# Flamingo block on one core: the context's projections move from a pass ahead of attention 1 into the ring of attention 1

## The edit

Pass C is gone. Its transposes (C_t), K projections (C_k) and V projections (C_v) become pieces of attention 1's ring: the first six stand among the second unit's tiles in the head, the other pieces follow one every 2.6 steps. ScalarE takes the results of C_t and C_v out of the ring, and ScalarE and VectorE those of C_k. The stacks of the first four heads are loaded chunk by chunk behind pass A's stores, with the last chunk's behind the first unit's maxima; the first tiles wait for their own chunk. The work on the routing index, which stood between pass A's first two chunks on VectorE, is spread over its last three. The other stacks are loaded a block at a time, 0.9 steps apart. All biases come in one load and are split into parts during pass A.

```diff
+APART = 0.9
+C_PACE = 2.6
+IN_HEAD = 6
...
+            pieces = []
+            for c in range(NC):
+                pieces += [("C_t", c, 0), ("C_t", c, 1)]
+                for w in range(2):
+                    pieces += [("C_k", c, w, 0), ("C_k", c, w, 1)] + [("C_v", c, w, half) for half in range(2 if c < NC - 1 else 1)]
+            at = float(self.start[1])
+            for k, piece in enumerate(pieces):
+                if k >= IN_HEAD:
+                    self.where[int(at)][2].append(piece)
+                now = int(at) if k >= IN_HEAD else -0.994 + 0.0005 * k
+                late = 1.0 if k >= IN_HEAD else 0.0001
+                if piece[0] == "C_v":
+                    self.sp.append((now + 1.6 * late, "cv", piece[1:]))
+                elif piece[0] == "C_k" and piece[3] == 1:
+                    self.sp.append((now + 4.2 * late, "ck", piece[1:3]))
+                elif piece[0] == "C_t" and piece[2] == 1 and piece[1] < NC - 1:
+                    self.sp.append((now + 1.7 * late, "ctx", piece[1] + 1))
+                if k >= IN_HEAD:
+                    at += C_PACE
+            self.sp.append((-0.995, "first", NC - 1))
...
+            among = len(self.head)
             self.first_tiles(1)
+            for k, piece in enumerate(pieces[:IN_HEAD]):
+                self.head.insert(among + (0, 1, 8, 9, 20, 29)[k], piece)
...
-            self.sp.append((at, "kv", (a, i % NG)))
+            at = max(at, 1.5)
+            self.sp += [(at + APART * blk, "kv", (a, i % NG, blk)) for blk in range(7)]
...
+            def store_ck(c, w):
+                n = 2 * c + w
+                dst = [scr_qk[f"k{w + 2}"][i, :, c * CH:(c + 1) * CH].rearrange("(o p) q -> p o q", p=P) for i in range(3)]
+                for part, (done, v) in enumerate((("c_hi", 2 * n + 2), ("c_mid", n + 1), ("c_lo", n + 1))):
+                    sp.wait_ge(sem(done), START + v)
+                    sp.dma_start(dst[part], c_parts[part]).then_inc(sem("ck_out"), 16)
+            def store_cv(c, w, half):
+                empty(sp, PLANS[1].ring, ("C_v", c, w, half))
+                for h in range(half, 2 if c == NC - 1 else half + 1):
+                    sp.dma_start(rows_of_v(w + 1, c * CH + 2 * P * h, 2 * P), vst_c.rearrange("p r h d -> p r (h d)"))\
+                      .then_inc(sem("cv_out"), 16)
+            def load_first(c):
+                for w in range(2):
+                    sp.wait_ge(parts_out[w], START + 48 * (c + 1))
+                sp.wait_ge(v_out, START + 16 * (c + 1))
+                at = slice(c * CH, c * CH + CH)
+                for blk in range(6):
+                    for stack, name, of in ((stackK, "k1", K_PARTS), (stackQ, "q1", Q_PARTS)):
+                        sp.dma_start(stack[0][D * blk:D * blk + D, :, at],
+                                     scr_qk[name][of[blk], 0:64, at].rearrange("(h d) q -> d h q", d=D))\
+                          .then_inc(sem(f"first_in_{c}"), 16)
+                sp.dma_start(vg[0].rearrange("p k h d -> p k (h d)")[:, R * c:R * c + R, :],
+                             scr_v["v1"][at, 0:128].rearrange("(k p) n -> p k n", p=P)).then_inc(sem(f"first_in_{c}"), 16)
...
+                    load_ctx(0)
...
+                store_v(c)
+                if c > 0:
+                    load_first(c - 1)
...
+            def split_ck(c, w):
+                n = 2 * c + w
+                pool.wait_ge(sem("c_mid"), START + n + 1)
+                pool.wait_ge(sem("ck_out"), START + 48 * n)
+                pool.tensor_tensor(c_parts[2], c_rest, c_parts[1], ALU.subtract).then_inc(sem("c_lo"), 1)
...
+                def turned_ctx(c, cc):
+                    b = full(act, plan.ring, ("C_t", c, cc))
+                    n = CH if c < NC - 1 else P
+                    act.activation(xT[:, cc, 0:n], ps[:, b, 0:n], ACT.Copy).then_inc(sem("ring_act_1"), 1)
+                def high_k(c, w, oc):
+                    b = full(act, plan.ring, ("C_k", c, w, oc))
+                    n = CH if c < NC - 1 else P
+                    if (c, w, oc) == (0, 0, 0):
+                        act.wait_ge(v_out, START + 16 * NC)
+                    act.wait_ge(sem("ck_out"), START + 48 * (2 * c + w))
+                    if w == 0:
+                        act.activation(c_parts[0][:, oc, 0:n], ps[:, b, 0:n], ACT.Copy).then_inc(sem("c_hi"), 1)
+                    else:
+                        act.activation(c_parts[0][:, oc, 0:n], ps[:, b, 0:n], ACT.Identity, bias=bias_col["bk3"][:, oc:oc + 1])\
+                           .then_inc(sem("c_hi"), 1)
+                def take_v(c, w, half):
+                    b = full(act, plan.ring, ("C_v", c, w, half))
+                    nr = 2 if c < NC - 1 else 1
+                    act.wait_ge(sem("vst_c_made"), START + 2)
+                    act.wait_ge(sem("cv_out"), START + 16 * (4 * c + 2 * w + half))
+                    act.activation(vst_c[:, 0:nr, :, 0:D],
+                                   ps[:, b, 0:nr * E].rearrange("p (r h d) -> p r h d", h=H, d=D), ACT.Copy)\
+                       .then_inc(sem("ring_act_1"), 1)
+                def middle_k(c, w):
+                    n = 2 * c + w
+                    empty(act, plan.ring, ("C_k", c, w, 1))
+                    act.wait_ge(sem("ck_out"), START + 48 * n)
+                    act.activation(c_parts[1], c_rest, ACT.Copy).then_inc(sem("c_mid"), 1)
...
-                i = NC + c
-                project(i, wt["wk2"], 2, 2 * i - 1)
-                project(i, wt["wk3"], 4, 2 * i)
-                if c < NC - 1:
-                    turn_x(i + 1)
-                project_v(i, wt["wv2"], NC + 2 * c)
-                project_v(i, wt["wv3"], NC + 2 * c + 1)
...
+            def c_t(ring, c, cc):
+                pe.wait_ge(sem(f"ctx_in_{c}"), START + 16)
+                b = enter(ring, ("C_t", c, cc))
+                for r in range(tiles_in(c)):
+                    mm = pe.transpose(ps[:, b, r * P:(r + 1) * P], hb[:, r, cc * P:(cc + 1) * P], identf[:, :])
+                mm.then_inc(sem("ring_full_1"), 1)
+            def c_k(ring, c, w, oc):
+                empty(pe, ring, ("C_t", c, 1))
+                b = enter(ring, ("C_k", c, w, oc))
+                n = tiles_in(c) * P
+                for cc in range(2):
+                    mm = pe.matmul(ps[:, b, 0:n], wt[f"wk{w + 2}"][:, cc, oc * P:(oc + 1) * P], xT[:, cc, 0:n],
+                                   start=(cc == 0), stop=(cc == 1))
+                mm.then_inc(sem("ring_full_1"), 1)
+            def c_v(ring, c, w, half):
+                if (c, w, half) == (0, 1, 0):
+                    pe.wait_ge(sem("bias_made"), START + 32)
+                b = enter(ring, ("C_v", c, w, half))
+                for r in range(min(2, tiles_in(c))):
+                    dst, at = ps[:, b, r * E:(r + 1) * E], (2 * half + r) * P
+                    for cc in range(2):
+                        mm = pe.matmul(dst, xT[:, cc, at:at + P], wt[f"wv{w + 2}"][:, cc, :], start=(cc == 0),
+                                       stop=(cc == 1 and w == 0))
+                    if w == 1:
+                        mm = pe.matmul(dst, ones[:, :], bias_row["bv3"], start=False, stop=True)
+                mm.then_inc(sem("ring_full_1"), 1)
...
+                    if (a, g) == (1, 0):
+                        pe.wait_ge(sem(f"first_in_{qc}"), START + 16 * 13)
+                    else:
+                        pe.wait_ge(sem(f"kv_in_{g % 2}"), kv_count(a, g))
...
-            attend(1, ((proj_t, 16), (v_staged, 12), (sem("ones_made"), 2), (sem("staging"), N_STAGING)))
+            attend(1, ((proj_t, 2 * NC), (v_staged, NC), (sem("ones_made"), 32), (sem("staging"), N_STAGING)))
...
+            pass_a(1)
+            read_index()
+            pass_a(2)
+            for r in range(R):
+                first_entry(r)
+            pass_a(3)
+            rows_to_move()
+            def rest_k(ring, c, w, oc):
+                b = full(dve, ring, ("C_k", c, w, oc))
+                n = CH if c < NC - 1 else P
+                dve.wait_ge(sem("c_lo"), START + 2 * c + w)
+                dve.wait_ge(sem("c_hi"), START + 2 * (2 * c + w) + oc + 1)
+                if w == 0:
+                    dve.tensor_tensor(c_rest[:, oc, 0:n], ps[:, b, 0:n], c_parts[0][:, oc, 0:n], ALU.subtract)\
+                       .then_inc(freed(ring), 1)
+                else:
+                    dve.scalar_tensor_tensor(out=c_rest[:, oc, 0:n], in0=ps[:, b, 0:n], scalar=bias_col["bk3"][:, oc:oc + 1],
+                                             in1=c_parts[0][:, oc, 0:n], op0=ALU.add, op1=ALU.subtract)\
+                       .then_inc(freed(ring), 1)
```

More of the change, by code:

```diff
@@ L152, in __init__ @@
         self.order = self.head + [i for w in self.where for slot in w for i in slot] + self.tail
-        self.ring = Ring(str(run), [i for i in self.order if i[0] not in self.NO_ENTRY], (), (4, 5, 6))
+        self.ring = Ring(str(run), [i for i in self.order if i[0] not in self.NO_ENTRY], ("C_t", "C_v"), (4, 5, 6))
```

(149 more changed lines are left out.)

175 lines of the change are left out of this document (73 added, 102 removed).

## The computation

```python
x = x + tanh(g_xattn[0]) * L0_xattn(layernorm(x), ctx)     # 16 heads of 16, x is 2048 x 256
x = x + tanh(g_ffn[0]) * L0_ffn(layernorm(x))              # shared and routed experts
x = x + tanh(g_xattn[1]) * L1_xattn(layernorm(x), ctx, ctx) # 16 heads, ctx is 1601 x 256
x = x + tanh(g_ffn[1]) * L1_ffn(layernorm(x))
# L0_xattn(inputs, context):
a = mha(inputs, inputs, inputs, Wk1, Wv1, Wq1, Wo1, bo1, masked=True)     # attention 1, causal
a = norm(inputs + a)
c = mha(context, context, a, Wk2, Wv2, Wq2, Wo2, bo2, masked=False)       # attention 2
# L1_xattn is attention 3, with K = ctx @ Wk + bk, V = ctx @ Wv + bv
```

## Where the time went without the edit

| | us |
|---|---|
| median of 3 runs | 2339.38 (2335.96 to 2342.9) |
| the profiled execution, its time | 2339.38 |
| its span in the profile | 2337.4 |
| TensorE busy with matmuls | 2160.2 (92%) |
| VectorE busy | 1740.9 (74%) |
| ScalarE busy | 1214.6 (52%) |

### Profiler output for the unedited kernel

One profiled execution on the slowest core, in us unless ns is written; L12 is line 12 of the kernel. 1 busy time (PEld: TensorE's weight loads), 2 busy tenths in 40 slices (PEclk: granted clock), 3 DMA queues, 4 the chain that ended last, 5 costly groups with the idle time before them and its releaser, 6 DMA issues.

```text
span 2337.4 us, 33497 instructions
## 1 busy us (share of the span) xinstructions
PE 2160.2 (92%) x11786; PEld 826.8 (35%) x11786; DVE 1740.9 (74%) x3304; ACT 1214.6 (52%) x1357; POOL 297.2 (13%) x468
## 2 busy tenths in 40 slices
PE   4859999999989999999999889589999999999898
PEld 2532333333333333333333244323333333332465
DVE  6459888887677989898887557578888888883321
ACT  2323566655544666666664533116666666667111
POOL 2431114212231000000000003200000000000000
PEclk8977999999999999999999899869999999999899
DMA  7875041503014105023001304233005031000100
GB/s 210 193 260 74 2 58 18 71 5 46 22 33 81 22 2 74 1 27 48 2 34 41 64 19 129 81 68 53 2 1 74 2 57 19 1 2 1 41 18 18
DMA packets 96973, 115.34 MB, mean 49 GB/s; under 512 B 11872, under 2 KB 80371, under 8 KB 96435
## 3 DMA queue, kind: packets, MB, share of 16 engines
q1 hardware_dynamic: 95730, 110.37, 23.0%
q0 software_dynamic: 1088, 2.89, 0.5%
HBM read 70.43 MB, written 43.06 MB: 49 GB/s over the span
## 4 chain that ended last, share of the span: by engine, by line
PE 79%; DVE 12%; issue 3%; DMA 2%; ACT 2%; SPq 1%; POOL 1%; POOLq 0%; DVEq 0%; ACTq 0%
PE ps L1378 22%; PE ps L1356 20%; PE ps L1410 18%; DVE mxb L1806 7%; PE ps L1532 4%; PE ps L1289 3%; PE ps L1541 2%; PE ps L1296 1%; PE ps L1238 1%; PE ps L1388 1%; PE ps L1475 1%; PE ps L1246 1%; PE ps L1279 1%; DMA scr_v<-arena 1%; PE ps L1290 1%
## 5 line engine op out<-in xcount | busy, mean ns | idle before, releaser
L1806 DVE TENSOR_REDUCE mxb<-ps 128x1 f32<-128x512 f32 (+4 forms) x2304 | 1355.2, 646 | 141.2 <-PE ps L1356 117.5
L1072 ACT ACTIVATE arena<-ps 128x1024 f32<-128x1024 f32 (+4 forms) x1152 | 1076.7, 985 | 681.5 <-PE ps L1410 679.9
L1356 PE MATMUL ps<-arena 96*128 96x512 bf16 (+2 forms) x2688 | 778.2, 347 | 40.3 <-DVE mxb L1806 26.4
L1410 PE MATMUL ps<-arena 99*128 99x512 bf16 (+3 forms) x2304 | 647.5, 374 | 7.7 <-DMA arena<-scr_m 7.0
L1378 PE MATMUL ps<-arena 128*32 128x512 f32 (+4 forms) x4608 | 598.5, 592 | 3.0 <-POOL arena L919 1.7
L1356 PEld LDWEIGHTS ps<-arena 96*128 96x128 bf16 x2688 | 216.7, 98 | 641.7 <-issue 513.7
L1410 PEld LDWEIGHTS ps<-arena 99*128 99x128 bf16 (+1 forms) x2304 | 213.1, 99 | 246.5 <-ACT arena L1072 36.2
L857 POOL CAST mparts<-mneg 16x128 bf16<-16x128 f32 x48 | 13.5, 281 | 1195.0 <-DVE mneg L1820 1185.0
L1378 PEld LDWEIGHTS ps<-arena 128*32 128x32 f32 (+1 forms) x4608 | 91.1, 108 | 200.4 <-issue 171.6
L1532 PE MATMUL ps<-xT,arena 128*128 128x512 f32 x192 | 85.8, 608 | 1.2 <-ACT xT L1006 1.2
L819 POOL TENSOR_TENSOR rs<-ve,mhalf 128x4 f32<-128x4 f32 (+1 forms) x34 | 35.2, 1035 | 384.7 <-DVE ve L1715 235.4
(11 more groups left out here) (230 smaller groups left out, 1332.3 us busy)
## 6 DMA issues: line engine op xcount, KB each, us to landing
arena<-scr_k SPq DMA_DIRECT2D x72, 256.0 KB, 8.7
arena<-scr_q SPq DMA_DIRECT2D x60, 256.0 KB, 13.1
scr_v<-arena SPq DMA_DIRECT2D x12, 1024.0 KB, 5.7
arena<-scr_v SPq DMA_DIRECT2D x12, 1024.0 KB, 18.2
scr_k<-arena SPq DMA_DIRECT2D x36, 256.0 KB, 3.3
scr_q<-arena SPq DMA_DIRECT2D x36, 256.0 KB, 2.3
arena<-scr_q SPq DMA_DIRECT2D x48, 64.0 KB, 2.4
scr_m<-mparts SPq DMA_DIRECT2D x144, 4.0 KB, 1.4
```

Of the source, the lines that this page charges most:

```text
L1072: act.activation(probs[2 * (s % 2) + pair][0:kn, :, c0:CH], ps[0:kn, 2 * pair:2 * pair + 2, c0:CH], ACT.Exp, scale=scales[plan.units[u][0] ...
L1356: mm = pe.matmul(ps[:, b, at:at + n], sq[0:QROWS, j, q0:q0 + P], sk[0:QROWS, j, kb * CH:kb * CH + n], start=True, stop=not masked)
L1410: mm = pe.matmul(ps[0:kn, j, c0:CH], sk[0:QROWS + 3, j, kt * P:kt * P + kn], sq[0:QROWS + 3, j, qc * CH + c0:qc * CH + CH], start=True, st ...
L1806: dve.tensor_reduce(dst, ps[:, b, 0:nj * n].rearrange("p (j n) -> p j n", j=nj), AX.X, ALU.max).then_inc(ring_free, 1)
```

## A guess before measuring

Chains of small work bound the kernel ahead of the steps, TensorE in the steps. The first tile 84 us earlier, less 5, 42 and 12, gives 25, kept as 22: 2317 us, range 2294 to 2342.

## Timing with the edit

Run time went up by 0.61%.

The kernel after takes 2350.82 us in the median (2347.4 to 2356.34), the kernel before beside it 2337.61: a ratio of 1.0061, interval 1.0046 to 1.0076. It is slower by 13 us in the medians and by 14 in the ratio. The profiled execution's span is 2352.8 us against 2337.4; with a time of 2354.54 us it is one of the slower ones of the kernel after, 3.7 over its median, so that differences read from this trace may be a few us large.

A forecast was written before the change was run, and what follows sets the result against it.

The forecast's parts named there:

- prices for what was added: Head and steps: the added pieces cost 5 us in the head, 42 in the steps and 12 in waits.
- The waits ahead of the first tile are given back, 84 us: Between pass A and the first tile: 82 us removed, pass A also shortened; first tile near 80, not 163.76.
- The pieces in the head lengthen it by 5 us: Head: six pieces take 8 us of TensorE and may lengthen the head by 5 us from its 25.
- The work in the steps is paid in full, 42 us: Steps: the other 42 us of pieces fall where TensorE has 2 us in 100 free, so paid fully.
- Waits between the engines, 12 us: Some forty pieces: engines wait for each other over ring banks, the single V buffer and ScalarE's order, 12 us.
- The risk that was named for the other side: ScalarE waits for each V store, delaying exponentials and TensorE 1.2 us or more per piece; about 2365 us; slower: 0.11.
- a margin for the queue: Sum: the gain of 25 us is kept as 22, since stores share the queue with stacks and maxima.

## Looking back

### Why the prediction was wrong

The main cause: the projections left a stretch of waits and came into one that TensorE's work bounds. Taking them out ahead of attention 1 brought the first tile forward by 80.2 us, from 163.76 to 83.60. All of this was spent again: 17.3 us in the head (the tiles of maxima ahead of the first step of attention), and 80.5 us in the steps up to the end of unit 12 of 0 to 47, where TensorE works 57.1 us more and waits 23.4 us more. From unit 15 on the two kernels run alike. So the prediction failed in its prices for what was added: it put them at 59 us, and 97.8 were paid.

- *The waits ahead of the first tile are given back, 84 us.* This held, with 80.2 measured. The index work still held TensorE up for 10.99 us in pass A (14.21 before), and its last part only moved behind the first tile, as the next step shows.
- *The pieces in the head lengthen it by 5 us.* This step was furthest off for its size. The head grew by 17.3 us, from 25.2 to 42.5. The granted clock is 0.73 there, a mix of 1.2 and 2.4 GHz, and two K pieces took 5.71 us, where pass C's rate gives 3.5 (half of 7.03). While the pieces ran no tile was made, and VectorE, which bounds the head, was idle for 13 us. With the six pieces taken out of the head alone, the head took 29.1 us and the kernel 2343.26; its ratio to the kernel before fell from 1.0061 to 1.0020, 10 us. So the pieces cost the head 13.4 us. The prediction had no term for the rest: the last of the index work holds VectorE until 87.72 us, and the first maximum comes 4.1 us after the first tile, where it came 0.5 us after it before.
- *The work in the steps is paid in full, 42 us.* The mechanism held: with half of the contraction of K and V left out TensorE's busy time in the steps and their length both fell by 16.0 us, and the kernel took 2335.03 us. The size was off by 15 us, the largest miss of the sum: busy time grew by 57.1 us. A piece that stands alone between tiles took more than its share of a long run of matmuls. A K piece took 1.93 us in the chain, where a quarter of pass C's 7.03 is 1.76; a V piece of attention 3 (half a chunk) with its new bias matmuls took 2.55 us (174.62 to the next tile at 177.17), where half of 3.62 is 1.81; the prediction had no term for these bias matmuls. Over ten such K pieces and six such V pieces that is an estimated 6 us. Another part is slow clock: it was 0.59 from 192 to 200 us, behind the longest wait, and with a second V buffer alone 6.2 us of busy time went.
- *Waits between the engines, 12 us.* They were 23.4, as TensorE's idle time went from 12.6 to 36.0. The risk that was named for the other side, ScalarE waiting for each V store ahead of the exponentials, came true in two long waits and not at each of some forty pieces. What TensorE waited for there was the bank of the ring that ScalarE's late copy had still to empty. It lost 9.4 us behind such copies and then ran slowly; a second staging buffer alone brought the kernel to 2342.39 us, a ratio of 1.0013 to the kernel before, 11 us less. One V store took 8.61 us to land, issued behind a block of a stack and ahead of two more, against a median of 3.4 us for its kind. The Trainium skill's page "DMA: Bandwidth & Descriptors", section "Queues, rings and completion order", says that each DMA engine consumes descriptors in ring order; the 8.61 us behind an earlier load agree with it. With those blocks loaded together again this wait was gone and the kernel took 2346.95 us, 4 to 5 us less, but with an interval that overlaps that of the kernel after.

In the sum, 25 us of gain were expected (22 with a margin for the queue) and 15.4 of loss came in the profiled executions: 4 from the start, 12 from the head, 15 from the work and 11 from the waits, less 2 that later units give back. Taking the pieces out of the head and giving V a second buffer, both together, brought 2336.52 us, a ratio of 0.9991 (0.9982 to 1.0000) to the kernel before. So those two prices turned an even trade into a loss; without them there is still no real gain, as the steps hold 61.0 us more of TensorE's work and 12.5 of waiting against a first step that is 75.6 us earlier.

What stays open: the 8.7 us behind VectorE, which waits for ScalarE's half of a K piece, and the 4.2 us behind GpSimd's cut, which stands behind its own part of the pieces, were read from the trace and not taken away. The index work at the start of the head was not moved either, and some 3 of the 15 us of work stay without an account.

### What to carry to other kernels

Work moved out of a stretch with idle time into one that an engine bounds is paid there at that engine's full price, so the gain is only the idle time left behind, here some 30 of the 80 us by which the first tile came forward, and every new wait comes out of it. In the kernel before TensorE was busy for 51.24 of the 82.00 us ahead of the first tile (stretch, length, busy us and count of TensorE, its weight loads, VectorE, ScalarE and GpSimd, granted clock, DMA share, GB/s):

```profile
81.70:163.70 82.00, 51.24 (x187) 33.96 (x185) 34.67 (x29) 20.12 (x24) 34.93 (x12) 0.83 0.90 231
```

Price a piece by what it takes alone between other work and at the clock of the place where it will stand, not by its share of a long run. An engine that feeds the bounding one should not wait for a store: give its output a second buffer before its work is moved among the steps, which was worth 8 to 11 us here.

### What the runs showed of the hardware

One idle time of 5.0 us on TensorE, which ended at 191.41 us, was followed by a clock of 0.59 from 192 to 200 us, with the engine busy all through these 8 us. A shorter one of 2.36 us, ended at 385.33, was followed by a V piece whose first four matmul records took 1.76 us, where those of another took 1.13. With a second V buffer, which takes away the first of these waits but not the second, TensorE was busy for 6.2 us less from the first step to the end of unit 12, and idle for 8.3 us less. In the head without pieces the clock was 0.51 over the whole stretch, while TensorE was busy for 22.0 of 29.4 us. A 512 KB store, of a kind that lands in 3.4 us in the median, took 8.61 us with loads issued just before and behind it in the same queue.
